# Reordering GpSimd's gathers and copies in a conditioned LoRA kernel

## The chip, the cores and the metric

The kernel runs on one core of a Trainium2 chip. The metric is the device time of one execution in microseconds (us), as the median of several runs. The profile shows one execution. Its engines are PE (TensorE matmul), PEld (TensorE weight load, beside PE), DVE (VectorE), ACT (ScalarE), POOL (GpSimd) and SP (SyncE, which issues most of the DMAs here).

## The reference, cut to what matters

x has 64 samples of 32 rows and 512 columns, in fp32. Each sample is mixed by one of 16 condition matrices of 32 x 32 and then goes through a 512 x 512 linear layer with a LoRA branch of rank 32, whose A is chosen by the sample's label. Both steps are residual.

```
x = x + einsum('bct,bcd->bdt', x, weights[condition])          # 64 x 32 x 512
base  = einsum('bsi,oi->bso', x, W)                            # W is 512 x 512
low   = einsum('bsi,bir->bsr', x, lora_A[labeler_index])       # rank 32
delta = einsum('bsr,or->bso', low, lora_B_w) * 0.5
x = x + base + delta
```

## The kernel before

Four samples of 32 rows fill the 128 partitions and make one tile, so there are 16 tiles, in four quads of four tiles (quad k holds tiles 4k to 4k+3). The two steps are swapped: the linear layer and the LoRA branch are applied to x first (u), then each quad is mixed by its condition matrices (y), since the mixing acts on rows and the layer on columns. Both identities are folded into the matrices, W + I on the diagonal and condition matrix + I. Tiles 14 and 15 are the exception: their rows are mixed first and then go through the layer, so that the kernel doesn't end on a mixing. In the code LAST is 14, and QUADS is 4.

The five engines have each an instruction list of their own, written out by hand, and are joined by semaphores alone. An engine works strictly in its list's order: what stands behind a waiting instruction waits too.

PE (lines 600 to 799) does for each quad k: `low_group` (x times the selected A, line 624), `mix_quad` of the quad before (line 653), `spread_low` (line 633) and then `main_tile` for each tile. The layer is computed with x and W split into a high and a low part, three matmuls for each chunk (lines 642, 643, 644), and `delta_tile` (line 648) adds the LoRA part. In quad 1 `mix_rows_of_last` (line 678) mixes the rows of tiles 14 and 15, and the last mixing is `mix_two`. What PE needs of POOL's work is waited for with `s_a_pool` (selected A, for the first two tiles of a quad), `s_mix` (a quad's mixing matrices) and `s_mix_last` (those of tiles 14 and 15).

POOL (lines 242 to 347) makes three things:

- `gather(t)` (line 291) fetches a tile's condition matrices from HBM by an indirect DMA, with row numbers made on the chip. Each of the 16 gathers moves 16 KB into its own place of `w0_sel` (the profile calls it w_sel).
- `select_a(k)` (line 300) copies the chosen A for eight samples, the first half of quad k, into `a_sel`. The positions are read into registers first, by `positions(k)`. ScalarE copies the other half of the quad (line 405).
- `mix_of(k)` (line 307) adds the identity to a quad's gathered matrices and writes `mix`, which has one place only. So it waits for the gathers to land and for PE to have mixed the quad before (`s_y`). `mix_of_last` (line 313) does so for tiles 14 and 15, into a tile of its own, and waits for the gathers alone.

In the kernel before two more waits on `s_y` stand in POOL's list, one ahead of the gathers of tiles 14, 15 and 4 to 7 (line 335), one ahead of the gathers of tiles 8 to 13 (line 343).

DVE (lines 458 to 598) transposes x (line 469), makes the low parts of x (`split_x`, line 492, which reads two tensors of SBUF) and copies half of u out of PSUM. `s_xlo` counts the low parts, and PE waits for it ahead of each tile. ACT makes the high parts, copies the other half of u, and y. SP loads x pair by pair and stores y.

Of the kernel before, what the change touches and what calls it, by code (L numbers as in the profile page):

```python
# [36 lines left out]
def conditioned_lora_kernel(nc, x, cond, label, W0, W, A, Bw, out):  # L37
    B, S, T = x.shape
    NL, _, R = A.shape
    O = W.shape[0]  # L40
    BT = P // S
    TILES = B // BT
# [10 lines left out]
    LAST = TILES - 2  # L53
# [15 lines left out]
    with ExitStack() as ctx:  # L69
# [6 lines left out]
        def sem(name):  # L76
            return ctx.enter_context(nc.semaphore(name))
# [98 lines left out]
        s_y = sem("s_y")  # L176
# [66 lines left out]
        def _(pool):  # L243
# [15 lines left out]
            def positions(k, part=slice(0, HS)):  # L259

                first = QS * k
                _, ats = nc.values_load_multi_w_load_instructions(  # L262
                    a_at[0:1, first + part.start:first + part.stop], engines=(mybir.EngineType.Pool,), min_val=0,
                    max_val=(NL - 1) * C * R,
                    skip_runtime_bounds_check_because="the label was clamped to 0..NL-1 on the chip")
                return ats
# [16 lines left out]
            ats = positions(0, slice(0, BT))  # L283
            diag_w(W_ORDER[1])
            ats = ats + positions(0, slice(BT, HS))
# [3 lines left out]
            def gather(t):  # L289

                nc.gpsimd.indirect_dma_start(  # L291
                    out=w0_sel[:, t, :], out_offset=None, in_=W0_rows,
                    in_offset=bass.IndirectOffsetOnAxis(ap=w0_row[:, t:t + 1], axis=0),
                ).then_inc(s_w0_in[t // 4] if t < LAST else s_w0_last, 16)

            def select_a(k, ats):

                first = QS * k
                for i in range(HS):
                    nc.gpsimd.tensor_copy(a_sel[:, first + i], a_sb[:, bass.ds(ats[i], C * R)]).then_inc(s_a_pool, 1)  # L300

            def mix_of(k, n=4):

                pool.wait_ge(s_w0_in[k], 16 * n)
                if k:
                    pool.wait_ge(s_y, k)
                nc.gpsimd.tensor_tensor(mix[:, 0:n], w0_sel[:, 4 * k:4 * k + n],  # L307
                                        fold_id[:].unsqueeze(1).broadcast_to([P, n, S]), ALU.add).then_inc(s_mix, 1)

            def mix_of_last():  # L310

                pool.wait_ge(s_w0_last, 32)
                nc.gpsimd.tensor_tensor(mix_last[:], w0_sel[:, LAST:TILES],
                                        fold_id[:].unsqueeze(1).broadcast_to([P, 2, S]), ALU.add).then_inc(s_mix_last, 1)
# [15 lines left out]
            select_a(0, ats)  # L330
            select_a(1, positions(1))
            mix_of(0)
            select_a(2, positions(2))
            ats = positions(3)
            pool.wait_ge(s_y, 1)
            gather(LAST)
            gather(LAST + 1)
            for t in range(4, 8):
                gather(t)
            mix_of_last()  # L340
            select_a(3, ats)
            mix_of(1)
            pool.wait_ge(s_y, 2)
            for t in range(8, LAST):
                gather(t)
            mix_of(2)
            mix_of(3, LAST - 12)

        @blk.scalar
        def _(act):  # L350
# [43 lines left out]
            def select_a(k):  # L394

                first = QS * k + HS
                if k == 0:
                    act.wait_ge(s_a_at, 2)
                    act.wait_ge(s_a_in, 16)
                _, ats = nc.values_load_multi_w_load_instructions(  # L400
                    a_at[0:1, first:first + HS], engines=(mybir.EngineType.Activation,), min_val=0,
                    max_val=(NL - 1) * C * R,
                    skip_runtime_bounds_check_because="the label was clamped to 0..NL-1 on the chip")
                for i in range(HS):
                    nc.scalar.activation(a_sel[:, first + i], a_sb[:, bass.ds(ats[i], C * R)], COPY).then_inc(s_a_act, 1)  # L405
# [415 lines left out]
```

## Time and profile before

| what | us |
|---|---|
| median of 3 runs | 75.12 (74.53 to 75.76) |
| the profiled execution | 75.13 |
| its span, first to last instruction | 73.3 |
| PE busy in it | 69.0 |
| POOL busy in it | 32.5 |

The span is what the trace shows. The execution's time has 1.8 us more that lies around it. In a timeline row the first number is the start in us from the span's beginning, the second the time that the row's instructions cover, and the bracket tells how long the engine was idle before and what released it. "x8" are eight instructions in a row of one kind.

### The profile page before, as it was taken

What the parts mean: (1) busy time and instruction counts of PE and PEld (TensorE: products, weight loads), DVE (VectorE), ACT (ScalarE), POOL (GpSimd) and SP (SyncE); (2) the same over time, 40 slices, a digit from 0 to 9 for tenths busy, and PEclk for the clock granted to TensorE, in tenths of its full rate; (3) what the DMA queues carried; (4) which work ended last, traced back from release to release, by engine and by line L of the source; (5) the groups of instructions that cost most, each with busy time, mean ns of one, the idle gap of its engine ahead of it and who ended that gap; (6) DMA issues with size and microseconds to landing.
All of it is one profiled execution on the core that took longest, in us unless ns stands there. A gap on an engine that the chain in (4) does not pass through costs nothing.

```text
span 73.3 us, 2439 instructions
## 1 busy us (share of the span) xinstructions
PE 69.0 (94%) x1006; PEld 55.4 (76%) x1006; DVE 41.6 (57%) x64; ACT 34.9 (48%) x83; POOL 32.5 (44%) x75
## 2 busy tenths in 40 slices
PE   4997999999999999999999999999999999999940
PEld 3776999987886868888687588888876788858930
DVE  4018759999389799919972669439016190223220
ACT  1534668789033975629701453825905438004100
POOL 4642678889991047778932058867000100000000
PEclk9999999999999999999999999999999999999999
DMA  1899999555298560038983000059910000599694
GB/s 9 288 249 325 256 230 218 110 148 141 83 235 254 156 153 14 9 87 194 281 241 99 9 4 16 20 132 177 247 44 9 0 0 0 111 193 266 188 239 157
DMA packets 11727, 10.25 MB, mean 140 GB/s; under 512 B 1092, under 2 KB 9028, under 8 KB 11716
## 3 DMA queue, kind: packets, MB, share of 16 engines
q1 hardware_dynamic: 11200, 9.83, 54.2%
q0 software_dynamic: 512, 0.26, 1.8%
q8 instruction: 8, 0.13, 0.7%
q14 instruction: 3, 0.02, 0.1%
q10 hardware_dynamic: 4, 0.00, 0.0%
HBM read 5.90 MB, written 4.19 MB: 138 GB/s over the span
## 4 chain that ended last, share of the span: by engine, by line
PE 88%; POOL 4%; issue 2%; POOLq 1%; DVE 1%
PE p_u L642 18%; PE p_u L644 17%; PE p_u L643 17%; PE p_low L624 7%; PE p_y L653 5%; PE p_u L648 4%; PE p_fold L633 3%; PE p_y L642 3%; PE p_y L686 3%; PE p_y L644 3%; PE p_y L643 3%; PE p_y L678 1%; POOL fold_id L256 1%; POOLq L262 1%; PE p_fold L695 1%
## 5 line engine op out<-in xcount | busy, mean ns | idle before, releaser
L642 PE MATMUL p_u<-m_hi,xt_hi 128*128 128x512 f32 (+2 forms) x66 | 24.1, 365 | 0.0
L644 PE MATMUL p_u<-m_hi,xt_lo 128*128 128x512 f32 (+2 forms) x66 | 23.3, 354 | 0.0
L643 PE MATMUL p_u<-m_lo,xt_hi 128*128 128x512 f32 (+2 forms) x66 | 23.3, 353 | 0.0
L291 POOL DMA_INDIRECT w_sel<-in_L_cond_weights,w_row x16 | 17.3, 1082 | 11.7 <-PE p_y L653 7.5
L642 PEld LDWEIGHTS p_u<-m_hi,xt_hi 128*128 128x128 f32 x66 | 12.5, 189 | 2.2 <-issue 0.6
L644 PEld LDWEIGHTS p_u<-m_hi,xt_lo 128*128 128x128 f32 x66 | 12.5, 189 | 1.8
L643 PEld LDWEIGHTS p_u<-m_lo,xt_hi 128*128 128x128 f32 x66 | 12.5, 189 | 1.6
L469 DVE STREAM_TRANSPOSE xt<-x_sb 128x512 f32<-128x512 f32 x12 | 13.0, 1102 | 0.1
L498 DVE COPY u_sb<-p_u 128x512 f32<-128x512 f32 x6 | 4.2, 692 | 12.4 <-PE p_u L648 10.1
L370 ACT ACTIVATE xt_hi<-xt 128x512 fp32r<-128x512 f32 x12 | 6.9, 628 | 7.2 <-PE p_u L648 5.1
L492 DVE TENSOR_TENSOR xt_lo<-xt,xt_hi 128x512 fp32r<-128x512 f32 x12 | 8.4, 731 | 0.2
L300 POOL COPY a_sel<-a_sb 128x128 f32 x32 | 7.7, 287 | 0.0
L405 ACT ACTIVATE a_sel<-a_sb 128x128 f32 x32 | 6.7, 296 | 1.2 <-issue 1.2
L380 ACT ACTIVATE y_sb<-p_y 128x512 f32<-128x512 f32 x12 | 6.5, 600 | 0.0
L375 ACT ACTIVATE u_sb<-p_u 128x512 f32<-128x512 f32 x6 | 3.6, 595 | 6.1 <-PE p_u L648 5.9
L307 POOL TENSOR_TENSOR mix<-w_sel,fold_id 128x128 f32<-128x128 f32 (+1 forms) x4 | 2.0, 490 | 8.5 <-PE p_y L653 6.5
L410 ACT ACTIVATE low_stack<-p_fold 128x512 fp32r<-128x512 f32 x4 | 2.4, 599 | 6.6 <-PE p_fold L633 6.6
L624 PEld LDWEIGHTS p_low<-a_sel,xt 128*32 128x32 f32 x448 | 4.4, 110 | 1.4 <-issue 1.1
L648 PE MATMUL p_u<-b_stack,low_stack 128*128 128x512 f32 (+1 forms) x14 | 5.2, 382 | 0.0
L624 PE MATMUL p_low<-a_sel,xt 128*32 128x32 f32 x448 | 4.9, 199 | 0.0
L503 DVE COPY low_rep<-p_low 128x512 f32<-128x512 f32 x4 | 2.8, 692 | 2.8 <-PE p_low L624 2.8
L509 DVE TENSOR_TENSOR low_stack<-p_fold,low_stack 64x512 fp32r<-64x512 f32 x4 | 2.8, 695 | 2.6 <-ACT low_stack L410 2.6
(80 smaller groups left out, 79.5 us busy)
## 6 DMA issues: line engine op xcount, KB each, us to landing
x_sb<-in_x SPq DMA_DIRECT2D x24, 128.0 KB
out<-y_sb SPq DMA_DIRECT2D x12, 256.0 KB
w_sb<-in_L_cond_W SPq DMA_DIRECT2D x4, 256.0 KB, 4.4
x_rows<-in_x SPq DMA_DIRECT2D x2, 256.0 KB, 3.4
x_rows<-in_x SPq DMA_DIRECT2D x1, 512.0 KB, 5.4
out<-y_two SPq DMA_DIRECT2D x4, 128.0 KB
a_sb<-in_L_cond_lora_A SPq DMA_DIRECT2D x1, 320.0 KB
w_sel<-in_L_cond_weights,w_row POOLq DMA_INDIRECT x16, 3.9
```

The costliest lines, as they stand in the source:

```text
L291: nc.gpsimd.indirect_dma_start(out=w0_sel[:, t, :], out_offset=None, in_=W0_rows, in_offset=bass.IndirectOffsetOnAxis(ap=w0_row[:, t:t + 1 ...
L300: nc.gpsimd.tensor_copy(a_sel[:, first + i], a_sb[:, bass.ds(ats[i], C * R)]).then_inc(s_a_pool, 1)
L370: nc.scalar.activation(xt_hi[:, slot, :, P * u:P * (u + 1)], full, COPY).then_inc(s_xhi, 1)
L380: nc.scalar.activation(y_sb[:, k, i], p_y[i][:], COPY).then_inc(s_y_copied, 1)
L405: nc.scalar.activation(a_sel[:, first + i], a_sb[:, bass.ds(ats[i], C * R)], COPY).then_inc(s_a_act, 1)
L469: nc.vector.transpose(xt[:, p % 3, u].rearrange("p c (b s) -> p c b s", s=S), x_sb[:, slot, u].rearrange("p b (i c) -> p c b i", c=C)).the ...
L492: nc.vector.tensor_tensor(xt_lo[:, slot, :, cols], full, xt_hi[:, slot, :, cols].bitcast(F32), ALU.subtract).then_inc(s_xlo, 1)
L624: last = mm(p_low[S * b:S * (b + 1), R * u:R * (u + 1)], xt_of(t)[:, c, S * b:S * (b + 1)], a_sel[:, BT * t + b, R * c:R * (c + 1)], start ...
L642: mm(to, xt_hi[:, slot, c, rows], m_hi[:, c, cols], start=(c == 0 and first), stop=False)
L643: mm(to, xt_hi[:, slot, c, rows], m_lo[:, c, cols], start=False, stop=False)
L644: mm(to, xt_lo[:, slot, c, rows], m_hi[:, c, cols], start=False, stop=False)
L648: mm(bank[:, cols], low_stack[:, P * u:P * (u + 1)], b_stack[:, cols], start=False, stop=True).then_inc(s_u, 1)
```

## The change

POOL's list is put into another order, from the first mix on. The gathers of tiles 4 to 7 and of tiles 14 and 15 go ahead of `select_a(2)`, the gathers of tiles 8 to 11 ahead of `select_a(3)`, and those of tiles 12 and 13 behind `mix_of(2)`. The two waits on `s_y` that stood ahead of gathers are dropped; those inside `mix_of` stay. The positions of quad 3 are read where they are used. No other engine's list is changed.

```diff
@@ -330,20 +330,19 @@
             select_a(0, ats)
             select_a(1, positions(1))
             mix_of(0)
-            select_a(2, positions(2))
-            ats = positions(3)
-            pool.wait_ge(s_y, 1)
-            gather(LAST)
-            gather(LAST + 1)
             for t in range(4, 8):
                 gather(t)
+            for t in range(LAST, TILES):
+                gather(t)
+            select_a(2, positions(2))
             mix_of_last()
-            select_a(3, ats)
             mix_of(1)
-            pool.wait_ge(s_y, 2)
-            for t in range(8, LAST):
+            for t in range(8, 12):
                 gather(t)
+            select_a(3, positions(3))
             mix_of(2)
+            for t in range(12, LAST):
+                gather(t)
             mix_of(3, LAST - 12)
```

## Rows read from the trace of the kernel before

**Rows 1.** The page: span, and busy time of TensorE with its share and instructions.

```profile
span 73.3 us, 2439 instructions
...
PE 69.0 (94%) x1006; PEld 55.4 (76%) x1006; DVE 41.6 (57%) x64; ACT 34.9 (48%) x83; POOL 32.5 (44%) x75
```

**Rows 2.** Waits of PE: line, releaser, total us, times, longest us. These are all.

```profile
PE p_low L709 <- DVE warm L527: 1.1, 1, 1.1
PE p_y L686 <- POOL w_sb L281: 0.5, 1, 0.5
```

**Rows 3.** Windows: length, busy us of each engine, granted clock, DMA share, GB/s.

```profile
18.30:57.00 38.70, 38.69 (x804) 29.57 (x792) 25.35 (x34) 19.19 (x46) 20.05 (x39) 1.00 0.47 117
...
20.30:28.50 8.20, 8.20 (x190) 6.19 (x190) 7.22 (x10) 5.33 (x10) 3.41 (x11) 1.00 0.72 175
```

**Rows 4.** Waits of POOL ahead of gathers: total us, times, longest us.

```profile
POOL w_sel L291 <- PE p_y L653: 7.5, 2, 4.5
```

**Rows 5.** Timeline of POOL from the first mix on.

```profile
19.86 0.46 POOL L307 TENSOR_TENSOR mix<-w_sel,fold_id 128x128 f32<-128x128 f32 x1
20.26 1.94 POOL L300 COPY a_sel<-a_sb 128x128 f32 x8
26.69 1.29 POOL L291 DMA_INDIRECT w_sel<-in_L_cond_weights,w_row  x1 [4.49 <-PE p_y L653]
...
33.81 1.26 POOL L291 DMA_INDIRECT w_sel<-in_L_cond_weights,w_row  x1 [0.30 <-issue]
35.09 0.33 POOL L313 TENSOR_TENSOR mix_last<-w_sel,fold_id 128x64 f32<-128x64 f32 x1
35.36 1.93 POOL L300 COPY a_sel<-a_sb 128x128 f32 x8
39.33 0.46 POOL L307 TENSOR_TENSOR mix<-w_sel,fold_id 128x128 f32<-128x128 f32 x1 [2.04 <-DMA w_sel<-in_L_cond_weights,w_row]
42.77 0.98 POOL L291 DMA_INDIRECT w_sel<-in_L_cond_weights,w_row  x1 [2.98 <-PE p_y L653]
...
50.22 0.72 POOL L307 TENSOR_TENSOR mix<-w_sel,fold_id 128x128 f32<-128x128 f32 x1
57.43 0.32 POOL L307 TENSOR_TENSOR mix<-w_sel,fold_id 128x64 f32<-128x64 f32 x1 [6.49 <-PE p_y L653]
```

**Rows 6.** Timeline of PE and PEld where POOL's results, and tile 6's split, are first used.

```profile
29.68 0.39 PE L642 MATMUL p_u<-m_hi,xt_hi 128*128 128x512 f32 x1
...
35.67 0.80 PEld L678 LDWEIGHTS p_y<-x_rows,mix_last 32*32 32x32 f32 x64 [0.35 <-issue]
...
39.84 1.25 PEld L624 LDWEIGHTS p_low<-a_sel,xt 128*32 128x32 f32 x128 [0.35 <-issue]
...
41.21 1.15 PE L653 MATMUL p_y<-u_sb,mix 32*32 32x512 f32 x32
...
54.70 0.76 PE L624 MATMUL p_low<-a_sel,xt 128*32 128x32 f32 x64
...
55.99 1.14 PE L653 MATMUL p_y<-u_sb,mix 32*32 32x512 f32 x32
...
64.94 0.71 PE L653 MATMUL p_y<-u_sb,mix 32*32 32x256 f32 x32
```

**Rows 7.** Timeline of DVE: the splits of tiles 4 and 5, 6 and 7, 12 and 13.

```profile
25.84 1.28 DVE L492 TENSOR_TENSOR xt_lo<-xt,xt_hi 128x512 fp32r<-128x512 f32 x2
...
28.89 1.29 DVE L492 TENSOR_TENSOR xt_lo<-xt,xt_hi 128x512 fp32r<-128x512 f32 x2
...
49.63 1.86 DVE L492 TENSOR_TENSOR xt_lo<-xt,xt_hi 128x512 fp32r<-128x512 f32 x2
```

**Rows 8.** Lines 291 and 492 by themselves: ns min/median/max, first and last start.

```profile
L291 POOL DMA_INDIRECT w_sel<-in_L_cond_weights,w_row x16: 940/947/1478, 10.6 to 49.3; - x16
...
L492 DVE TENSOR_TENSOR xt_lo<-xt,xt_hi x12: 649/690/985, 13.3 to 50.5; 128x512 fp32r<-128x512 f32 x12
```

**Rows 9.** Groups of instructions: DVE's transposes of x; busy us, mean ns | idle before.

```profile
L469 DVE STREAM_TRANSPOSE xt<-x_sb 128x512 f32<-128x512 f32 x12 | 13.0, 1102 | 0.1
```

## The prediction
> **What bounds the kernel now.** I read the page first: the span is 73.3 us and TensorE (PE) is busy for 69.0 of it [rows 1]. Then the waits of PE: only two, both near the start, 1.1 us for the warm-up tile and 0.5 us for a diagonal of W [rows 2]. Then the windows: from 18.3 to 57.0 us, the stretch that holds almost all that the change moves, PE is busy 38.69 of 38.70 us at a granted clock of 1.00, the upper of its two levels (2.4 GHz) [rows 3]. A busy PE can hide a gap shorter than the overlap of two matmuls, but not one of a microsecond. GpSimd (POOL) waits in the same stretch for 7.5 us ahead of two gathers, 4.5 us at the longest [rows 4]. Nobody waits for POOL there, so this idle time is not on the path. The question is not what is won on POOL but whether the new order makes something late for PE.
>
> **When PE wants what POOL makes.** The first instructions that use it [rows 6]: mix_last at 35.67 us (weight load, line 678), quad 2's selected A tiles at 39.84, mix of quad 1 at 41.21, quad 3's A tiles at 54.70, mix of quad 2 at 55.99, mix of quad 3 at 64.94. Before, POOL had them ready [rows 5] at 35.42 (35.09 + 0.33), 22.20 (20.26 + 1.94), 39.79, 37.3 (just behind mix_last), 50.94 and 57.75. The tightest is mix_last, with 0.25 us.
>
> **What the change removes, adds and moves.** It removes two waits of POOL on the mixing of a quad, ahead of gathers only; each mix keeps its own such wait. No instruction is added: sixteen gathers, thirty-two copies and five mixes are there in both, as are the register loads of positions. SP's and ScalarE's queues are not touched. The transfers that move are the gathers', 16 KB each. So the working is POOL's new calendar, stage by stage.
>
> *Six gathers (tiles 4 to 7, 14, 15).* Mix 0 ends at 20.32 and the next gather starts 0.30 later, as gathers behind each other do, at 20.62. Gathers take 940 to 1478 ns with a median of 947 [rows 8]. Six at the fast pitch, as the six from 42.77 until mix 2 at 50.22 [rows 5], take 7.45: end 28.07. The six of before from 26.69 to 35.07 took 8.38 under a busy VectorE (DVE): end 29.0. All six at the worst 1.478 with five gaps of 0.30 take 10.37: end 31.0. I take 28.4, the fast row with one gather held to 1.29, because in this stretch DVE runs one pair of splits (25.84 to 27.12), the operation beside which the row at 26.69 was long [rows 5, 7].
>
> *Copies of quad 2's A tiles.* Eight in 1.94: 28.4 to 30.3 (latest 32.9). They come 8 us later than before, and are wanted at 39.84: hidden, by 9.5 us (7 at the worst).
>
> *mix_last.* The last gather before mix 1 ran from 33.81 to 35.07 and mix 1 started at 39.33 after a wait for that DMA: 4.26 us from a gather's end to its use. So mix_last starts at 28.4 + 4.26 = 32.7 and ends at 33.0 (latest 35.6). Wanted at 35.67: the slack grows from 0.25 to about 2.7, and is used up only at the worst end. A larger slack gains nothing, since PE did not wait before.
>
> *mix 1, gathers 8 to 11, copies of quad 3, mix 2.* mix 1 ends at 33.5 instead of 39.79 (wanted 41.21). Four gathers, 1.25 a pitch, end at 38.8 (worst 40.9). The copies end at 40.7 (worst 42.9) instead of 37.3, wanted at 54.70. Mix 2 waits for the landing, 38.8 + 4.26 = 43.1, and ends by 43.8 instead of 50.94, wanted at 55.99. Gathers 12 and 13 follow until 46.3 and land before 51. Mix 3 still waits for PE's mixing of quad 2 and stays at 57.43. None is late: cost zero, in PE's cover of several microseconds each. Were that cover gone, POOL's lateness would pass on to PE one to one.
>
> *DMA.* The gathers now start from 20.6 on, where the x loads have the DMA engines 0.72 busy [rows 3]. Six of 16 KB are 0.096 MB, 0.55 us at the 175 GB/s of that stretch. That is the upper bound for delaying an x load, zero the lower one. Twelve transposes of x waited 0.1 us in all for their input [rows 9], so loads arrive ahead and I take zero.
>
> *Neighbours on DVE.* This is the one place where I see a cost. Tile 6's split starts on DVE at 28.89 and takes 0.69, ending about when PE's first matmul of tile 6 starts, 29.68 [rows 6, 7]: no slack. Before, POOL was in gathers there. Now its copies of quad 2 are expected from 28.4 to 30.3. Two splits beside mix 2 (50.22 to 50.94) took 1.86 us instead of 1.29, one of them 985 ns against a median of 690, and that mix 722 ns [rows 5, 7, 8]. So an operation of POOL that reads SBUF can hold a split by 0.3 us. Bounds: zero if the split begins first or copies don't hold it; 0.3 if one does. A gain is excluded, as PE's pitch there is regular. My calendar can't say within 0.5 us who begins first, so I take 0.1.
>
> Sum, against the profiled execution's 75.13 us (span 73.3 and 1.8 around it; the median of the runs is 75.12): 75.13 - 0 + 0 + 0.1 = 75.2 us.
>
> **A rule weighed.** The gathers in DVE's company took at most 1478 ns each [rows 8]. The Trainium skill ("SBUF — State Buffer", section "SBUF: two separate sides") says that a DMA issued from GpSimd can't get its descriptors written while DVE runs certain operations on the port pair that the two share; the section "A bandwidth-pool intuition that's wrong (but worth ruling out)" of the same page has one that grows from about 620 to about 3100 ns. By that figure six gathers would last some 18.6 us, an estimate from that page, mix_last would be 8 us late and the kernel would take about 83 us. The trace disagrees with that size for the DVE operations that gathers met before; rival A is the same mechanism, priced from rows.
>
> **Rivals.**
>
> *A, gathers stretched, slower.* The six gathers now run beside DVE's copies of u, two pairs of operations on the low-rank path and transposes, a company in which the trace shows them only in part. If they grow, mix_last comes late and PE stands at line 678. It decides at 31.08 (35.67 - 0.33 - 4.26), a mean gather of 1.49 us. From 1.74 us on, PE is 1.5 us late and the time is over 76.6. For it: gathers did grow by half beside splits. Against it: none exceeded 1.478, and most of six would have to. If each took 1.9, the time is about 77.6 (six times 0.41 late). Chance 0.05.
>
> *B, the split of tile 6 starved, slower.* If DVE gets no turn between two of the eight copies, the split waits for all: copies from 28.8 to 30.75, split until 31.4, PE late by 1.8, 76.9 us. For it: the split has no slack and the copies follow each other without a gap. Against it: in the one overlap that the trace shows the hold was 0.3 us. It decides on whether the copies begin in the half microsecond before 28.89. Chance 0.04.
>
> *C, a gain at line 678.* PE's weight load sat idle 0.35 us ahead of mix_last's use, which came 0.25 us after mix_last was done. If that was POOL's doing, the change wins it: 74.8 us. Against it: the same 0.35 us stands ahead of line 624 at 39.84, where POOL had been ready for 17 us [rows 6], so it belongs to the change of tile shape. Chance 0.05.
>
> *D, the reorder does not show at all on POOL,* because something else holds the gathers. The wait on mixing is the only releaser named [rows 4]. The time would be 75.1 all the same; 0.02, counted with no change.
>
> **How the numbers follow.** The forecast, no change, has 0.84, with its own range 74.6 to 75.7 (three runs of the kernel before spread from 74.53 to 75.76, and a hold of 0.3 twice lies inside). D has 0.02, C 0.05, A 0.05, B 0.04. About 2% is what a measurement of this kernel can tell from no change. Over 2% faster is below 73.6, which no case reaches; I leave 0.03 for what I don't see, out of C and the forecast. Over 2% slower is above 76.6: most of A and B, 0.07. Within: 0.90. The range goes from 74.4, under C and the fastest run, to 76.2, into the small ends of A and B.
>
> **What would show it right or wrong.** Right: POOL's wait of 4.5 us ahead of the gathers is gone, mix_last ends near 33.0 and mix 2 near 43.8, PE still has no wait on POOL between 18 and 57 us, and its first matmul of tile 6 starts within 0.3 us of 29.68. A: a wait of PE at line 678, gathers above 1.5 us. B: splits of 1 us or more near 28.9 and a gap of PE at line 642. C: line 678's idle time falls well below 0.35 us. Wrong altogether would be a time outside the range with none of these.

## The result and the profile after

The changed kernel takes 81.55 us as the median of ten runs (80.84 to 87.28), the kernel before on the same chip 75.39 us (74.53 to 75.88). The ratio is 1.083, with a 95% interval of 1.077 to 1.088. Some runs of either kernel fall in a slower state, and ratios leave these out: here two runs of the changed kernel, at 86.8 and 87.3 us, and where an experiment's two runs lie over 1.5% apart, the lower one is the one to compare. The forecast was 75.2 us with a range up to 76.2. The profiled execution took 80.73 us, 5.6 us more than that of before, and so did its span. Lines behind the edit have numbers one lower than before (624 is now 623, 653 is 652).

The page of the changed kernel answers to [rows 1]. Its two rows in 40 slices (2 us each) give PE's busy tenths and the granted clock:

```profile
span 78.9 us, 2439 instructions
...
PE 71.8 (91%) x1006; PEld 56.8 (72%) x1006; DVE 41.1 (52%) x64; ACT 34.8 (44%) x83; POOL 31.4 (40%) x75
...
PE   4999999999993179999999999999999999999960
...
PEclk9999999999999995799999999999999999999999
```

POOL is busy a little less than before, as are DVE and ACT. The hole is PE's: slices 13 to 15 of its row read 3, 1, 7, and behind the hole the clock dips to 5 and 7 tenths. Its waits have new lines, which stand beside those of [rows 2]:

```profile
POOL mix L307 <- PE p_y L652: 23.1, 3, 11.7
...
DVE low_rep L502 <- PE p_low L623: 7.2, 4, 4.9
PEld p_low L623 <- issue: 4.9, 7, 1.3
...
PE p_low L623 <- issue: 3.4, 4, 1.2
```

"Issue" means that the profile shows nothing that the engine waited for. That alone doesn't exclude a semaphore: experiments 1 and 9 show it where PE stood for mix_last. But in this group PE's list has waits only ahead of each tile's 32 matmuls, and the gaps below come after 38, 40, 42 and 43. Line 623 is the matmuls of quad 1's tiles with the selected A, and DVE waits for them 4.9 us. The timeline of PEld tells how they came, one weight load for each matmul:

```profile
23.56 0.58 PEld L623 LDWEIGHTS p_low<-a_sel,xt 128*32 128x32 f32 x38 [0.35 <-issue]
25.46 0.14 PEld L623 LDWEIGHTS p_low<-a_sel,xt 128*32 128x32 f32 x2 [1.31 <-issue]
26.92 0.14 PEld L623 LDWEIGHTS p_low<-a_sel,xt 128*32 128x32 f32 x2 [1.32 <-issue]
27.63 0.11 PEld L623 LDWEIGHTS p_low<-a_sel,xt 128*32 128x32 f32 x1 [0.57 <-issue]
28.33 0.93 PEld L623 LDWEIGHTS p_low<-a_sel,xt 128*32 128x32 f32 x85 [0.60 <-issue]
29.31 0.28 PEld L652 LDWEIGHTS p_y<-u_sb,mix 32*32 32x32 f32 x32
```

The same 128 were one row before:

```profile
23.83 1.25 PEld L624 LDWEIGHTS p_low<-a_sel,xt 128*32 128x32 f32 x128 [0.35 <-issue]
```

Now 38 come at full pace, then five in 4.2 us, then 85 at full pace. POOL's timeline in that time answers to [rows 5]:

```profile
19.82 0.99 POOL L291 DMA_INDIRECT w_sel<-in_L_cond_weights,w_row  x1 [0.16 <-issue]
...
26.11 0.94 POOL L291 DMA_INDIRECT w_sel<-in_L_cond_weights,w_row  x1 [0.30 <-issue]
27.07 1.93 POOL L300 COPY a_sel<-a_sb 128x128 f32 x8
29.11 0.32 POOL L313 TENSOR_TENSOR mix_last<-w_sel,fold_id 128x64 f32<-128x64 f32 x1
31.62 0.46 POOL L307 TENSOR_TENSOR mix<-w_sel,fold_id 128x128 f32<-128x128 f32 x1 [2.19 <-PE p_y L652]
```

Six gathers run from 19.82 to 27.05, and the matmuls come back to pace 1.3 us after the last. Windows give the price of each stage, first of the changed kernel, then of the kernel before (length, busy us of PE, PEld, DVE, ACT and POOL, granted clock, DMA share, GB/s):

```profile
23.50:29.30 5.80, 2.39 (x129) 1.87 (x128) 1.01 (x2) 2.65 (x6) 4.95 (x12) 1.00 0.60 158
29.30:32.60 3.30, 3.30 (x46) 1.53 (x39) 2.91 (x4) 0.20 (x1) 0.91 (x3) 0.50 0.02 5
32.60:62.80 30.20, 30.20 (x492) 23.20 (x490) 16.99 (x23) 15.11 (x38) 8.25 (x15) 1.00 0.39 93
62.80:78.90 16.10, 13.55 (x115) 11.04 (x101) 4.29 (x8) 4.41 (x9) 0.32 (x1) 1.00 0.51 131
```

```profile
25.10:26.90 1.80, 1.80 (x47) 0.92 (x38) 1.67 (x3) 1.32 (x4) 0.21 (x1) 1.00 0.92 225
26.90:57.10 30.20, 30.19 (x493) 23.14 (x491) 18.83 (x25) 15.30 (x38) 15.94 (x23) 1.00 0.39 97
57.10:73.30 16.20, 13.47 (x106) 11.00 (x101) 4.29 (x8) 4.41 (x9) 0.32 (x1) 1.00 0.52 131
```

Quad 1's small matmuls last 5.75 us (23.56 to 29.31) instead of 1.29: 4.46 lost. The mixing, spreading and first matmuls of the next tile then run at a granted clock of 0.50, the lower level (1.2 GHz), behind a stretch in which PE was busy 2.39 of 5.80 us: 3.30 us instead of 1.80, 1.50 lost. The stage began 0.27 earlier, and the last one is 0.10 shorter: 4.46 + 1.50 - 0.27 - 0.10 = 5.6. From 32.60 on the kernel is as fast as before (30.20 us each), though four more gathers (32.28 to 37.12) run in it, beside tiles whose matmuls have 512 columns.

### The profile page after: what moved, and what is told of

It reads as the page before. It is cut to its first block, busy times and chain, and to the rows that moved or that the text cites. A ratio compares the mean times of both kernels' runs of the same rounds, so it can differ in the third digit from the quotient of the medians.

```text
span 78.9 us, 2439 instructions
## 1 busy us (share of the span) xinstructions
PE 71.8 (91%) x1006; PEld 56.8 (72%) x1006; DVE 41.1 (52%) x64; ACT 34.8 (44%) x83; POOL 31.4 (40%) x75
## 4 chain that ended last, share of the span: by engine, by line
PE 91%; issue 5%; DVE 1%
PE p_u L641 17%; PE p_u L643 16%; PE p_u L642 16%; PE p_low L623 8%; PE p_y L652 6%; PE p_u L647 4%; PE p_low L708 4%; PE p_fold L632 4%; PE p_y L685 3%; PE p_y L641 3%; PE p_y L643 2%; PE p_y L642 2%; PE p_y L677 1%; PE p_low L694 1%; PE p_fold L694 1%
## 5 line engine op out<-in xcount | busy, mean ns | idle before, releaser
L291 POOL DMA_INDIRECT w_sel<-in_L_cond_weights,w_row x16 | 16.4, 1022 | 4.5 <-issue 4.2
L623 PE MATMUL p_low<-a_sel,xt 128*32 128x32 f32 x448 | 5.9, 199 | 3.4 <-issue 3.4
L623 PEld LDWEIGHTS p_low<-a_sel,xt 128*32 128x32 f32 x448 | 5.0, 110 | 5.2 <-issue 4.9
L491 DVE TENSOR_TENSOR xt_lo<-xt,xt_hi 128x512 fp32r<-128x512 f32 x12 | 7.8, 685 | 0.3
L652 PE MATMUL p_y<-u_sb,mix 32*32 32x512 f32 (+1 forms) x128 | 5.0, 660 | 0.0
```

Of the source, the lines that this page charges most:

```text
L291: nc.gpsimd.indirect_dma_start(out=w0_sel[:, t, :], out_offset=None, in_=W0_rows, in_offset=bass.IndirectOffsetOnAxis(ap=w0_row[:, t:t + 1 ...
L491: nc.vector.tensor_tensor(xt_lo[:, slot, :, cols], full, xt_hi[:, slot, :, cols].bitcast(F32), ALU.subtract).then_inc(s_xlo, 1)
L623: last = mm(p_low[S * b:S * (b + 1), R * u:R * (u + 1)], xt_of(t)[:, c, S * b:S * (b + 1)], a_sel[:, BT * t + b, R * c:R * (c + 1)], start ...
L652: return mm(to[S * j:S * (j + 1), cols], mix[S * i:S * (i + 1), tile], u_sb[S * i:S * (i + 1), tile, at], start=True, stop=True)
```

## The experiments

A "gap" below is an idle time of PEld released by "issue". "Small matmuls" are those of line 624, 128 for a quad at 10 ns each; "drip" is a row of a few of them between gaps, as above. The 0.35 us of idle time ahead of a whole group stand there in the kernel before too, and are not counted.

**1. The first wait back in the changed kernel.**

```diff
             mix_of(0)
+            pool.wait_ge(s_y, 1)
             for t in range(4, 8):
```

> The changed order with the wait on the first mixing put back ahead of the six gathers, nothing else. Theory G (gathers in flight beside PE's small matmuls of quad 1 starve PE): no gather is in flight at line 623 of quad 1, PE has no stall there, about 75.4 us. Theory O (the new order of copies and gathers itself, with any start): still 80 us or more.

84.23 us (83.47 and 85.0), against 75.44 for the kernel before on that chip. Quad 1's small matmuls lost their gap, since the gathers now ran from 26.69 on. But the gathers of tiles 14 and 15 come last in the new order: the sixth gather ended at 35.06, the copies behind it at 36.99, POOL then waited 1.88 us for the landing, and mix_last came at 38.86. PE stood 3.95 us for it, and the 64 matmuls of line 678, now beside gathers 8 to 11, dripped. The timeline of PEld:

```profile
39.25 0.70 PEld L678 LDWEIGHTS p_y<-x_rows,mix_last 32*32 32x32 f32 x45 [3.95 <-issue]
40.31 0.21 PEld L678 LDWEIGHTS p_y<-x_rows,mix_last 32*32 32x32 f32 x5 [0.36 <-issue]
```

Both times expected were missed. The gap goes where gathers and small matmuls meet.

**2 and 3. Each wait dropped alone from the kernel before,** with the old order kept.

```diff
-            pool.wait_ge(s_y, 1)
             gather(LAST)
```

> The kernel before without its first wait on the mixing, order as before: the six gathers start at about 22.5 us, still ahead of the small matmuls of quad 1 at 23.8. Theory G: PE stalls inside the small matmuls of quad 1, 78 to 82 us. Theory O: the old order is kept, about 75.4 us.

82.73 us, ratio 1.098 (1.066 to 1.129). The gathers ran from 22.34 to 29.58, and quad 1's small matmuls came as 42, then 22 in six drips, then 64 from 30.70 on. No order was changed, so the missing wait alone is enough for a loss of the size of the changed kernel's. Which of the two losses is larger, the intervals leave open.

```diff
             mix_of(1)
-            pool.wait_ge(s_y, 2)
             for t in range(8, LAST):
```

> The kernel before without its second wait alone: the gathers of tiles 8 to 13 start at about 39.8 us, just as PE begins the small matmuls of quad 2. Theory G as a general rule: a stall of 3 us or more there, 78 us or more, though no x load runs at that time. Rival P (it takes x loads and gathers together, or this place of PE's program): no stall, about 75.4 us.

86.16 us, ratio 1.143 (1.131 to 1.155). The gathers ran from 40.76 to 48.00, and now quad 2's small matmuls dripped. PEld's timeline, cut:

```profile
40.42 0.50 PEld L623 LDWEIGHTS p_low<-a_sel,xt 128*32 128x32 f32 x46 [0.35 <-issue]
41.34 0.14 PEld L623 LDWEIGHTS p_low<-a_sel,xt 128*32 128x32 f32 x3 [0.42 <-issue]
42.05 0.18 PEld L623 LDWEIGHTS p_low<-a_sel,xt 128*32 128x32 f32 x5 [0.57 <-issue]
42.81 0.17 PEld L623 LDWEIGHTS p_low<-a_sel,xt 128*32 128x32 f32 x6 [0.58 <-issue]
...
47.86 0.20 PEld L623 LDWEIGHTS p_low<-a_sel,xt 128*32 128x32 f32 x4 [0.58 <-issue]
49.28 0.77 PEld L623 LDWEIGHTS p_low<-a_sel,xt 128*32 128x32 f32 x46 [1.22 <-issue]
```

46 at pace, 36 in nine drips, 46 at pace again 1.28 us behind the last gather's end. Between 41.34 and 49.28 that is 36 in 7.9 us, one each 0.22 us. A main tile takes one each 0.23 us (its rows start at 26.69, 26.93 and so on) and could live on that pace. But the pace is not one number: in the changed kernel it was 5 in 4.2 us, one each 0.84 us, on which a main tile would starve, and yet PE was busy for 4.84 of 4.84 us beside its four later gathers (32.28 to 37.12). So why main tiles never show it is not explained by the pace alone.

**4. PE's program longer by 64 matmuls of 32 x 32 in the warm-up,** in the changed kernel, to see whether the gap stays at a place of PE's list.

```diff
+            for i in range(64):
+                mm(p_low[0:R, 0:R], warm[0:R, 0:R], warm[0:R, 0:R], start=True, stop=True)
```

> The changed kernel with 64 tiny matmuls more in PE's warm-up, which shift its whole later program by 128 instructions and cost under 1 us. Theory G: the stall stays inside the small matmuls of quad 1, time 81 to 83 us. Rival F (PE's instructions come late, and the place hangs on where blocks of its program end): the stall moves to other instructions or goes, time 75.5 to 77 us if it goes.

90.62 us (89.71 and 91.53). PE was later by 2 us or more, so the six gathers (21.28 to 28.5) now met quad 0's small matmuls: 54 at pace from 20.68, 34 in eight drips, 40 at pace from 29.73. Quad 1's, with no gather beside them, had no gap (36.83, 128 in 1.26 us). Neither expectation of the place held, because the edit moved what met what; what it shows is that the gap of the small matmuls follows the gathers, not a quad. The run has another gap that the gathers don't explain: it begins at 39.40, and the gather that follows at 40.59. PEld's row behind it:

```profile
41.12 0.25 PEld L632 LDWEIGHTS p_fold<-ident,low_rep 128*128 128x128 f32 x2 [1.72 <-issue]
```

Experiments 14 and 15, where PE's list is longer too, also have a gap without a gather. Part of this run's 90.62 us is that gap's.

**5 and 6. The six later gathers as plain DMAs,** at the place of experiment 3: first issued by POOL, then by SP. Tiles 8 to 13 then get the first 128 rows in place of the selected ones.

```diff
-            pool.wait_ge(s_y, 2)
             for t in range(8, LAST):
-                gather(t)
+                nc.gpsimd.dma_start(out=w0_sel[:, t, :], in_=W0_rows[0:P, :]).then_inc(s_w0_in[t // 4], 16)
```

> As the run without the second wait, but the six indirect gathers of tiles 8 to 13 are six plain DMAs of the same size and shape issued by GpSimd at the same moment (they fetch the first 128 rows of the condition matrices, so tiles 8 to 13 get other matrices). Theory G1 (any transfer that GpSimd issues starves PE): PE's small matmuls of quad 2 stall by 3 us or more, 78 us or more. Theory G2 (the indirect form alone does it): no stall, about 75.4 us.

75.73 us (74.59 and 76.88), no gap. But in the profiled run the DMAs were issued from 42.45 on, with the small matmuls over at 43.0: they hardly met, so this run decides little; experiment 10 does it again.

```diff
+            sp.wait_ge(s_mix, 2)
+            for t in range(8, LAST):
+                sp.dma_start(w0_sel[:, t, :], W0_rows[0:P, :]).then_inc(s_w0_in[t // 4], 16)
             store(1)
...
-            pool.wait_ge(s_y, 2)
-            for t in range(8, LAST):
-                gather(t)
```

> The same six plain DMAs, issued by SyncE at the same moment (once mix 1 is done, about 39.8 us); GpSimd issues none for tiles 8 to 13, which get other matrices. Theory G1 or G2 (GpSimd's part in the transfer is what starves PE): no stall at quad 2's small matmuls, about 75.4 us. Rival T (the traffic of many small pieces beside PE is what does it): a stall of 3 us or more, 78 us or more.

75.35 us, ratio 0.997 (0.991 to 1.003). SP issued the six from 39.92 to 43.44, and the small matmuls of the same time had no gap. As many bytes at the same time do no harm, so it isn't the amount moved. PEld's row:

```profile
40.40 1.26 PEld L624 LDWEIGHTS p_low<-a_sel,xt 128*32 128x32 f32 x128 [0.35 <-issue]
```

**7. Two gathers ahead of the second wait,** four behind it.

```diff
             mix_of(1)
+            for t in range(8, 10):
+                gather(t)
             pool.wait_ge(s_y, 2)
-            for t in range(8, LAST):
+            for t in range(10, LAST):
```

> The kernel before, with only two of the six gathers (tiles 8 and 9) started ahead of the second wait, at about 39.8 us; the other four wait as before. Theory G with the stall as long as the gathers last: PE stalls by some 1.3 to 2 us (the two last 2.2 us and PE's queue covers the first part), 77 to 78.5 us with what the clock loses. If one gather in flight is enough for the whole stall: 85 us as with six.

77.28 us, ratio 1.027 (1.015 to 1.039). The two ran from 39.86 to 42.10, and the gaps behind the first 45 sum to 1.73 us (three of 0.57 or 0.58). With two gathers in place of six the loss is smaller.

**8. The first wait placed earlier,** on the small matmuls themselves in place of the mixing behind them.

```diff
-            pool.wait_ge(s_y, 1)
+            pool.wait_ge(s_low, 2)
             gather(LAST)
```

> The kernel before with its first wait moved from the end of quad 0's mixing to the end of quad 1's small matmuls (about 25.2 us): the six gathers start beside the mixing, 32 matmuls of 512 columns in 1.07 us, and miss the small matmuls. Theory G, with the small matmuls alone as the sensitive part: 75.4 us. If the mixing also needs instructions faster than they come beside a gather: PE stalls at line 653, 76 to 79 us.

78.2 us (77.42 and 78.99); the profile is of the run of 78.99. The gathers began at 25.39, the small matmuls and the mixing had no gap, and still it lost. PE had done line 633 at about 26.8, but ACT took up its result only at 30.38, and PE stood 2.23 us at line 648. ACT's row:

```profile
30.38 0.60 ACT L410 ACTIVATE low_stack<-p_fold 128x512 fp32r<-128x512 f32 x1 [4.04 <-remote]
```

Neither expectation foresaw that. Why ACT was late by 3.6 us beside gathers stays open.

**9. The changed kernel with both waits back,** and with quad 2's copies ahead of the first, as before the change.

```diff
             mix_of(0)
+            select_a(2, positions(2))
+            pool.wait_ge(s_y, 1)
             for t in range(4, 8):
...
-            select_a(2, positions(2))
             mix_of_last()
             mix_of(1)
+            pool.wait_ge(s_y, 2)
             for t in range(8, 12):
```

> The changed order of the gathers, but with both waits on the mixing put back where they keep gathers off the small matmuls, and quad 2's copies ahead of the first wait again so that the matrices of tiles 14 and 15 are not late. Theory G2 (indirect gathers beside bursts of small matmuls starve PE; the order of the gathers is harmless): 75.4 us, no stall. Theory O (the order costs): 78 us or more.

81.78 us, ratio 1.085 (1.074 to 1.095): a loss where the second theory expected none. There was no drip. The gathers of tiles 14 and 15 now came last, ended at 35.04, and mix_last waited for their landing, with PE behind it. Rows of POOL and of PEld:

```profile
39.15 0.32 POOL L313 TENSOR_TENSOR mix_last<-w_sel,fold_id 128x64 f32<-128x64 f32 x1 [4.11 <-DMA w_sel<-in_L_cond_weights,w_row]
```

```profile
39.54 1.09 PEld L679 LDWEIGHTS p_y<-x_rows,mix_last 32*32 32x32 f32 x64 [4.25 <-issue]
```

So the new order of the gathers costs about as much with the waits (1.085) as the changed kernel loses without them (1.083), by another way. In the changed kernel the order is harmless: the gathers are early, and mix_last was ready at 29.43.

**10. The first wait dropped, the six early gathers as plain DMAs of POOL.** Tiles 4 to 7, 14 and 15 get the first 128 rows.

```diff
-            pool.wait_ge(s_y, 1)
-            gather(LAST)
-            gather(LAST + 1)
-            for t in range(4, 8):
-                gather(t)
+            for t in (LAST, LAST + 1, 4, 5, 6, 7):
+                nc.gpsimd.dma_start(out=w0_sel[:, t, :], in_=W0_rows[0:P, :]).then_inc(
+                    s_w0_in[t // 4] if t < LAST else s_w0_last, 16)
```

> The kernel before without its first wait, with its six gathers of tiles 14, 15 and 4 to 7 replaced by six plain DMAs of GpSimd of the same size (these tiles get the first 128 rows of the condition matrices instead of their own). They start at about 22.3 us and cover the small matmuls of quad 1 at 23.8, which the plain DMAs at quad 2 hardly did. Theory G2 (the indirect form alone): no stall, about 75.4 us. Theory G1 (any transfer that GpSimd issues): a stall of 3 us or more, 79 us or more as with the gathers at this place (82.7).

75.34 us, ratio 1.001 (0.995 to 1.006). POOL issued from 21.86 to 25.13, and the small matmuls from 23.97 on were one row of 1.26 us. POOL's issuing and the small matmuls thus ran side by side for 1.16 us, while in experiment 3 the first gap began 0.16 us after the first gather's start. Beside experiment 2 only the kind of DMA differs, and with it the rows and POOL's time (3.27 us for six in place of 7.24); the two medians are 7.4 us apart.

**11. Fewer small matmuls:** experiment 3 with quad 2's cut to 32, the first quarter of x's columns alone.

```diff
-                    for c in range(C):
+                    for c in range(1 if k == 2 else C):
```

> As the run without the second wait (six gathers from 39.8 us), but quad 2's small matmuls cut to the first of four chunks, 32 pairs of weight load and matmul instead of 128 (so the LoRA part of quad 2 is incomplete). Theory Q (PE has some 40 pairs in its queue when a burst begins and is starved only behind these): no stall inside the 32, and a small one at most in the 32 of the mixing behind them; 74.5 to 77 us. If every small matmul beside a gather is slow from the first on: a stall of 2 us or more within the 32, 78 us or more.

76.75 and 83.59 us. The profile is of the first. Its six gathers ran from 41.18, so the 32 small matmuls (40.44 to 40.90) were over before them and test nothing. Only the mixing behind them met the gathers: its 32 weight loads came in one row of 0.28 us, 0.52 us after the small matmuls, a wait that PE's own row puts down to DVE's copy of u. ACT was late twice there, by waits of 3.69 and 2.71 us. The second run has no profile and is not explained. What a short burst does beside gathers is left to experiment 13.

**12. One gather ahead of the first wait.**

```diff
-            pool.wait_ge(s_y, 1)
             gather(LAST)
+            pool.wait_ge(s_y, 1)
             gather(LAST + 1)
```

> The kernel before with one of the six gathers ahead of the first wait: on GpSimd from about 22.3 to 23.3 us, over before PE's small matmuls of quad 1 begin at 23.8, while its packets are still on their way until about 25. If GpSimd's own work on the gather is what starves PE: no stall, 75.4 us. If the transfer in flight does it: a stall of 0.7 us or more inside the small matmuls, 76.2 us or more.

75.77 us, ratio 1.003 (0.997 to 1.009). POOL was on it from 21.81 to 22.80; its packets ran from 23.7 to 24.6, beside the small matmuls, which had no gap (23.71, 128 in 1.26 us). This speaks for POOL's time on the gather rather than its packets in flight, but doesn't settle it: the first 38 to 54 small matmuls come at pace anyhow, which covers about half of those packets' time, and where there were gaps, the pace came back only 0.5 to 1.3 us after POOL's last gather (experiments 7 and 3).

**13 to 15. A burst of small matmuls of its own** (32 x 32, result unused) in the kernel before, between the first two tiles of quad 2, beside the second set of gathers: 30 of them, then 80; then 80 later in the quad, behind the gathers.

```diff
                 delta_tile(p_u[0], 0)
+                if k == 2:
+                    burst(80)
                 pe.wait_ge(s_xlo, 4 * k + 2)
```

```diff
                     mix_rows_of_last()
+                if k == 2:
+                    burst(80)
                 pe.wait_ge(s_u_odd, 2 * k + 1)
```

> The kernel before with 30 matmuls of 32x32 more in PE's list between the first two tiles of quad 2 (about 45.7 us), while six gathers run (42.8 to 50.2 us). Alone, such a matmul took 33 ns in the run with PE's warm-up lengthened: 1.0 us for 30. Theory Q (some 40 pairs stand in PE's queue, behind these PE gets about 5 pairs in 0.73 us while a gather runs): 30 fit, no stall, 76.5 us. If PE is slow beside a gather from the first one on: 30 take over 4 us, 79 us or more.

> The same with 80 matmuls instead of 30 (2.65 us alone). Theory Q: about 50 come without a wait, the other 30 at 5 in 0.73 us, a stall of some 3 us with gaps inside the burst, and 1 us for the clock: 80.5 to 82.5 us. If the place beside gathers doesn't matter, and it is only quad-wise small products with what they read that are slow: 78.1 us, as outside.

> The same 80 matmuls two tiles later, at about 51.7 us, when the gathers are over. Theory Q: no gap inside the burst, 2.65 us more than the kernel before, 78.1 us. If a burst of so many instructions starves PE anywhere: as the run beside gathers.

Thirty: 77.03 us (76.12 and 77.93), in the run of 77.93 the burst one row of 1.02 us with gathers from 44.40 to 51.8. Eighty beside gathers (42.53 to 49.97): 87.8 us (86.25 and 89.35). Eighty outside: 83.29 us, ratio 1.108 (1.085 to 1.130). PEld's rows of the burst beside gathers, then PE's rows of the burst outside and of a later mixing:

```profile
45.62 1.59 PEld L758 LDWEIGHTS p_low<-warm 32*32 32x32 f32 x48 [0.35 <-issue]
47.48 0.17 PEld L758 LDWEIGHTS p_low<-warm 32*32 32x32 f32 x3 [0.27 <-issue]
48.19 0.20 PEld L758 LDWEIGHTS p_low<-warm 32*32 32x32 f32 x4 [0.54 <-issue]
...
51.05 1.14 PEld L758 LDWEIGHTS p_low<-warm 32*32 32x32 f32 x20 [1.21 <-issue]
```

```profile
51.75 2.70 PE L758 MATMUL p_low<-warm 32*32 32x32 f32 x80
...
62.91 1.05 PE L653 MATMUL p_y<-u_sb,mix 32*32 32x512 f32 x5 [1.35 <-issue]
```

The bursts themselves did as the theory says: 30 without a gap, 80 starved from the 49th on, 80 without gathers in one row. The times of the two with 80 did not: both also have a gap (2.00 and 2.25 us of PEld) inside the mixing of quad 2, with no gather near it and after the same 27 of its 32 matmuls. That the place in PE's list is the same speaks for something that goes by the list, but these runs don't settle it. Behind the burst outside, matmuls of 512 columns came each 0.43 us instead of 0.23 for 3.4 us, the lower clock again.

**16. The changed kernel with its first six gathers as plain DMAs of POOL.** Tiles 4 to 7, 14 and 15 get the first 128 rows.

```diff
-            for t in range(4, 8):
-                gather(t)
-            for t in range(LAST, TILES):
-                gather(t)
+            for t in (4, 5, 6, 7, LAST, LAST + 1):
+                nc.gpsimd.dma_start(out=w0_sel[:, t, :], in_=W0_rows[0:P, :]).then_inc(
+                    s_w0_in[t // 4] if t < LAST else s_w0_last, 16)
             select_a(2, positions(2))
```

> The changed kernel with its first six gathers replaced by six plain DMAs of GpSimd of the same size at the same place in the list (tiles 4 to 7, 14 and 15 get the first 128 rows of the condition matrices instead of their own). Theory G2 as the whole cause of the change's loss: no stall at quad 1's small matmuls, 75.4 us. If something else of the new order costs as well: above 76.5 us.

75.16 us (75.12 and 75.19), ratio 0.999 (0.980 to 1.019), span 73.2. Rows of POOL and of PEld:

```profile
20.06 3.27 POOL L334 DMA_DIRECT2D w_sel<-in_L_cond_weights  x6
```

```profile
23.80 1.25 PEld L622 LDWEIGHTS p_low<-a_sel,xt 128*32 128x32 f32 x128 [0.35 <-POOL a_sel L300]
```

The order and the missing waits are those of the changed kernel, and all of its loss is gone: without the six indirect gathers ahead of and beside the 128 small matmuls nothing of the 5.6 us is left. The plain DMAs were issued by 23.33, before the small matmuls, so this run doesn't part the form from POOL's shorter time on it; experiment 10, where the two overlap, does so for 1.16 us. (The bracket of PEld's row names POOL's copies, but those that PE waits for there, of quad 1's A tiles, were over before mix 0 began at 19.66.) No version here beats the kernel before: PE has nothing to gain from POOL, so the best that an order of POOL can do is to cost nothing.

## Why the prediction was wrong

**The calendar of POOL held, as far as POOL sets it.** The first gather came at 19.82 (20.62 was forecast), the six ended at 27.05 (28.4), the copies at 29.00 (30.3), mix_last at 29.43 (33.0), the four later gathers at 37.12 (38.8). mix_last was earlier than worked out because its rows had landed within 2.06 us of the last gather's end, not 4.26. Mix 1 (32.08 against 33.5) and mix 2 (48.77 against 43.8) were set by PE, which was by then late itself. Nothing that PE wanted from POOL was late, as forecast.

**The step that failed** is in "Neighbours on DVE": "This is the one place where I see a cost". The company of the moved gathers was looked for on the DMA engines and on DVE, and never on PE, whose feed was taken as given. With it fell what was drawn from "Nobody waits for POOL there", that to remove POOL's waits costs nothing; the sum has them at 0. The two waits had a use that the list of semaphores does not show: experiments 2 and 3 drop one each and lose 10% and 14%. They kept gathers behind the small matmuls of quads 1 and 2. Each of the twelve gathers behind a wait in [rows 5] begins after the row of line 624 that precedes it in time (23.83 in the trace, 39.84 in [rows 6]), the four at the start end ahead of the first such row, so the trace of before has no gather beside one. So the new time of the gathers put them beside work of PE beside which no row showed them. Other new neighbours got bounds from the nearest rows; this one got neither a bound nor a place among the rivals.

**What takes the place of that step.** While POOL works on indirect gathers, short matmuls come through slowly: one pair of weight load and matmul in about 0.2 to 0.3 us (36 in 7.9 us in experiment 3, 22 in 6.4 us in experiment 2), in the changed kernel only 5 in 4.2 us. The first 38 to 54 of a burst come at pace all the same (the first rows of the changed kernel and of experiments 1 to 4, 7 and 14), as if a store of them stood ready. Matmuls of 512 columns, one in 0.23 us, show no loss; 128 at 10 ns each use up such a store in about 0.6 us and then drip. It needs all three: gathers in the same time (4), indirect ones (6, 10, 16), and a burst longer than what comes at pace (13 against 14). After it the clock stands at its lower level for 3.3 us, 1.5 us more. Against the forecast's sum, the terms are DVE 0 in place of 0.1, the stall 4.46 and the clock 1.50.

**What stays open** is by which path a gather on POOL holds PE's instructions. Both pages of the profile show a queue of kind "instruction" with 8 packets and 0.13 MB, 16 KB each, so instructions do come by DMA while the kernel runs. The Trainium skill ("Runtime: NRT & Kernel Launch", section "Instruction fetch mechanics") says that each sequencer fetches its instructions in blocks of 16 KiB over a DMA queue of its own while it executes, at a cost that is mostly hidden. The packets' size agrees with that; that such a fetch is what the gathers hold up, no run here shows, and the packets' times speak against it. In the changed kernel one packet of that queue moved at 19.8 and the next at 29.8, and PE was back at pace at 28.33, between them. (A second queue of that kind has three smaller packets, one of them at 25.6, in the middle of the stall.) In experiment 2 they moved at 20.6 and 32.0, with PE back at 30.70; in experiment 3 one moved at 44.5, and the drip went on until 49.28. So no packet's arrival ended these stalls. The gaps of experiments 4, 14 and 15 that no gather explains did not end with one either (41.12 between packets at 38.2 and 42.2; 62.91 in experiment 15 between 60.3 and 64.0), and their cause is open too.

**The rivals.** A (gathers stretched, mix_last late) fell in the changed kernel. Its line 291:

```profile
L291 POOL DMA_INDIRECT w_sel<-in_L_cond_weights,w_row x16: 940/945/1412, 10.0 to 50.3; - x16
```

The gathers took at most 1.41 us, the six in question 0.94 to 0.99. The rule that was weighed, of gathers that grow to some 3.1 us beside DVE (the Trainium skill, "SBUF — State Buffer", section "A bandwidth-pool intuition that's wrong (but worth ruling out)"), would have given about 83 us; the time came near it, but not by that way, and the trace disagrees with that size here too. B fell: no split took over 0.70 us. C fell: line 677 still sat idle for 0.35 us ahead of its weight loads. D fell: the reorder shows on POOL in full. The forecast's 0.07 for slower stood on A and B alone, and neither was what happened.

## What to carry to other kernels

A wait that seems to guard nothing may be keeping two engines' work apart in time; before it is dropped, list for the new time what runs on every engine, PE's short matmuls included, and ask whether a row of the trace shows them beside each other. On this chip's evidence, indirect gathers of GpSimd belong beside long matmuls, and bursts of over some 40 short ones belong where no gather runs. Plain DMAs did no harm there, but those of the experiments fetched fixed rows; one that picks its rows was not tried. When a profile shows an idle PE with "issue" as its releaser, look at what the other engines do in just those microseconds, and prove it by changing only their kind of work.

## What the runs showed of the hardware that was not expected

- Beside indirect gathers on GpSimd, a burst of short matmuls comes at pace for 38 to 54 pairs of weight load and matmul, and then at one pair in 0.2 to 0.3 us in six experiments, one in 0.84 us in the changed kernel. Beside plain DMAs of the same 16 KB no such burst dripped, whether GpSimd issued them (0.54 us of POOL each, 3.27 for six) or SP.
- Beside gathers ACT waited 2.71 to 4.04 us in experiments 8 and 11, each time for what the profile calls "remote". The cause is open.
- From the end of a gather to the use of its rows at most 2.06 us were needed in the changed kernel (copies filled the time, and mix_last did not wait behind them), but 4.11 passed in a wait for the landing in experiment 9, and 4.26 before.
- PE's clock went to its lower level after the stall, and also after a burst of 80 matmuls of 32 x 32 in which PE was busy for the whole 2.70 us.
